# Four graph layers on one core: inputs laid out ahead of the launch, first-level difference filters, a new order of the pieces

## The chip, the cores and the metric

One NeuronCore of a Trainium2 chip runs the whole program. The time is that of one execution on the device, in microseconds (us). The engines are TensorE (PE: matmuls and transposes into PSUM banks), VectorE (DVE), ScalarE (ACT), GpSimd (POOL) and SyncE (SP, which here only issues DMAs). Each runs its own instruction stream in order; semaphores join them.

## The reference, cut to what matters

64 graphs of 128 nodes with 128 features go through four layers, each followed by a residual addition and a layer norm.

```python
# layer 0, per graph: a conv branch, a message branch with exp(-distance) * adj, a GRU gate
xc = x.T;  h = relu(bn1(conv1(xc)))                 # 1 tap
x_conv = relu(bn2(conv17(h)) + xc).T                # 17 taps along the nodes
A = exp(-dist(x @ w_se.T + b_se)) * adj
x_nmp = A @ relu(x @ w_msg.T + b_msg)
gi, gh = concat(x_conv, x_nmp) @ w_ih.T + b_ih, x @ w_hh.T + b_hh
r, z = sigmoid(gi_r + gh_r), sigmoid(gi_z + gh_z);  n = tanh(gi_n + r * gh_n)
x = layernorm(x + (1 - z) * n + z * x)
# layer 1: graph attention, 4 heads, leaky relu logits masked by adj, softmax, @ h
# layer 2: dot-product attention, 8 heads, masked by adj, softmax, @ v, @ Wo + bo
# layer 3: sigmoid(s1[:, None] + s2[None, :]) * adj, rows normalised, @ h
# x = layernorm(x + layer(x)) after each
```

`adj` is symmetric, and the node mask is all ones.

## The kernel before, in words

Four graphs are a quad, and 16 quads run through a software pipeline. Each engine has a list of named pieces (ORDERS, L64) of the form (piece, how many quads behind, further arguments). `run` (L334) walks steps t = 0, 1, 2, ... and emits each engine's list once per step, a piece (name, 5, ...) for quad t - 5; nothing else sets the order. So within one step TensorE works on the first layer of one quad and on the later layers of older quads. The banks are fixed: A, B and C hold the first layer, D the second (`l1_...`), F, G and H the third (`l2_...`), I the last (`l3_...`).

Ahead of the loop stands a prologue. SP, ScalarE and GpSimd issue some 36 DMAs for weights and vectors; TensorE transposes the 17 taps, the gate weights and other matrices (L553 to L565); VectorE and ScalarE copy them out of PSUM, and VectorE works out scales, the product of W1 with a, tap sums and constants (L1100 to L1157). Pieces start when all that is done.

For each quad SP loads x and adj as they lie in memory (L376, L377; four runs of 512 bytes per partition) into single buffers. TensorE transposes both (L543 into banks A and B), ScalarE copies x0T out (L918), VectorE adjT (L1196), and makes the mask (L1200). SP's load of the next quad waits until both transposes and the mask are done.

The conv with 17 taps is worked out with differences. h is kept as even and odd nodes. `l0_sum` (L633) takes 9 filters of 256 columns on the odd half with sums of neighbouring taps. The rest, `l0_conv` (L658), stands on a second level of differences: GpSimd makes `hd` (L509, L510: even minus odd) and from it `dd` (L516, L518), and TensorE runs 26 filters of 128 columns, 17 into bank C and 9 into bank A. VectorE puts the result together (L1219, twice L1230, L1233).

Every float32 matmul of TensorE is two records in the trace, a float32 transpose and a bfloat16 matmul one. The third layer's q and k go out to DRAM in three bfloat16 parts and come back stacked (`l2_parts`, `l2_fetch`); the negative row maxima take the same way (`l2_rows`: transpose L793, copy L1053, write L413, read L417), and `l2_weights` (L804) needs them.

## Time and profile before

| | us |
|---|---|
| median of 3 timed runs | 1025.37 (1023.94 to 1028.61) |
| the profiled execution | 1020.12 |
| its span | 1018.2 |
| TensorE busy | 866.4 (85%) |
| VectorE busy | 640.8 (63%) |
| ScalarE busy | 594.9 (58%) |
| GpSimd busy | 291.6 (29%) |

Busy time of TensorE counts the tail of each matmul, so the distance from the start of one group to the start of the next is the better measure of what it costs. In the timeline each row is a merged group: its start, how long it was busy, engine, line, output bank <- inputs, shape, count, and in brackets how long the engine had been idle before it and what it waited for.

### The profile page before, as it was taken

The numbers are of one execution on the slowest core, as the hardware profiler recorded it, in microseconds if no ns is written. First come the engines' busy times: TensorE is split into PE (matmuls) and PEld (weight loads), VectorE is DVE, ScalarE is ACT, GpSimd is POOL, SyncE is SP. The second block draws the span as 40 slices with busy tenths as digits, with TensorE's granted clock in tenths as the row PEclk, the third lists the DMA queues.
The fourth block names the chain that finished last, engine by engine and source line by source line (L and its number), as shares of the span: only waits on it lengthen the run. The fifth ranks groups of instructions, "written<-read, shape, count | busy, mean of one in ns | idle before, by whom it ended". The sixth has DMA issues, their size and how long they took to land.

```text
span 1018.2 us, 19426 instructions
## 1 busy us (share of the span) xinstructions
PE 866.4 (85%) x6774; PEld 616.4 (61%) x6774; DVE 640.8 (63%) x1936; ACT 594.9 (58%) x1625; POOL 291.6 (29%) x367
## 2 busy tenths in 40 slices
PE   3878889989898989898999999898989897766442
PEld 3645647576666767675757676666767675544232
DVE  3243455464958586777777685859595766755544
ACT  2245656666666766766767676766667665743221
POOL 5120413050515142332424140505151421331010
PEclk8999898999999999999999999999999998888685
DMA  4000021112121212122221221121212021212100
GB/s 123 21 22 1 24 87 50 60 61 64 59 69 58 81 57 74 65 64 67 62 68 61 67 66 55 48 79 58 81 57 84 34 69 49 60 57 84 45 11 21
DMA packets 63239, 59.16 MB, mean 58 GB/s; under 512 B 5250, under 2 KB 55639, under 8 KB 62967
## 3 DMA queue, kind: packets, MB, share of 16 engines
q1 hardware_dynamic: 62358, 57.26, 17.6%
q8 instruction: 54, 0.88, 0.4%
q0 software_dynamic: 304, 0.66, 0.3%
q14 instruction: 43, 0.34, 0.1%
q10 hardware_dynamic: 480, 0.01, 0.0%
HBM read 40.74 MB, written 17.17 MB: 57 GB/s over the span
## 4 chain that ended last, share of the span: by engine, by line
PE 60%; DVE 23%; issue 7%; ACT 3%; POOL 2%; DMA 2%; SPq 1%; DVEq 0%; POOLq 0%; ACTq 0%
PE bankC L658 6%; PE bankB L633 4%; PE bankA L658 4%; DVE x L1175 3%; DVE stats L1164 2%; PE bankH L818 2%; PE bankD L543 2%; PE bankI L871 2%; PE bankB L612 2%; PE bankF L759 2%; PE bankH L543 2%; POOL rstd L483 2%; PE bankA L681 2%; PE bankG L760 2%; PE bankF L804 2%
## 5 line engine op out<-in xcount | busy, mean ns | idle before, releaser
L481 POOL TENSOR_SCALAR ve<-mv 128x4 f32<-128x4 f32 x64 | 20.6, 321 | 497.4 <-DVE mv L1169 496.2
L994 ACT ACTIVATE p<-zl,nm 128x128 f32<-128x128 f32 x244 | 94.6, 396 | 24.5 <-DVE nm L1268 24.4
L984 ACT ACTIVATE zl<-bankD,h1e 128x128 f32<-128x128 f32 x244 | 69.4, 368 | 35.1 <-PE bankD L725 32.5
L658 PE MATMUL bankC<-dd,w2T 128*128 128x128 f32 x544 | 78.3, 279 | 0.0
L633 PE MATMUL bankB<-h,tap2T 128*128 128x256 f32 x256 | 77.0, 399 | 0.7 <-ACT ea L936 0.7
L658 PEld LDWEIGHTS bankC<-dd,w2T 128*128 128x128 f32 x544 | 69.1, 189 | 4.1 <-issue 3.0
L483 POOL TENSOR_TENSOR rstd<-ve,half 128x4 f32<-128x4 f32 x64 | 68.3, 1067 | 5.3
L502 POOL TENSOR_TENSOR pieces<-rest,pieces 128x512 bf16<-128x512 f32 x32 | 36.4, 1158 | 80.7 <-ACT pieces L1047 80.7
L1290 DVE TENSOR_REDUCE nm<-bankF 128x4 f32<-128x512 f32 x64 | 44.0, 687 | 20.8 <-PE bankF L784 19.3
L1268 DVE TENSOR_REDUCE nm<-zl 128x4 f32<-128x512 f32 x61 | 41.5, 680 | 20.3 <-ACT zl L984 20.2
L994 ACT ACTIVATION_READ_ACCUMULATOR p<-zl,nm 128x1 f32 x244 | 47.5, 195 | 0.0
L1290 DVE TENSOR_REDUCE nm<-bankG 128x4 f32<-128x512 f32 x64 | 43.8, 685 | 3.7 <-PE bankG L784 3.7
L497 POOL TENSOR_TENSOR rest<-qf,pieces 128x512 f32<-128x512 f32 x32 | 40.4, 1282 | 15.1 <-ACT pieces L1042 15.1
L1239 DVE TENSOR_SCALAR r1T<-rT 128x512 f32<-128x512 f32 x16 | 6.8, 427 | 58.1 <-ACT rT L951 58.1
L1069 ACT ACTIVATE o2T<-bankH 128x128 f32<-128x128 f32 x61 | 16.9, 278 | 43.7 <-PE bankH L543 42.2
L525 POOL TENSOR_TENSOR aT<-ea,adjT 128x512 f32<-128x512 f32 x16 | 20.3, 1269 | 77.1 <-ACT ea L936 77.1
L633 PEld LDWEIGHTS bankB<-h,tap2T 128*128 128x128 f32 x256 | 40.7, 190 | 2.3 <-ACT ea L936 0.9
L1164 DVE BATCH_NORM_STATS2 stats<-y 128x6 f32<-128x128 f32 x192 | 41.6, 279 | 0.6
L1299 DVE RECIPROCAL rc<-bankH 128x8 f32<-128x8 f32 x61 | 12.5, 205 | 46.0 <-PE bankH L543 45.9
L782 PE MATMUL bankF<-mask,ident 128*128 128x512 bf16 x64 | 24.9, 388 | 18.4 <-DVE nm L1290 9.7
L871 PE MATMUL bankI<-h3x,w2raw 128*128 128x129 f32 x128 | 25.4, 330 | 17.7 <-DVE y L1359 9.6
L1001 ACT ACTIVATE p1T<-bankD 128x512 f32<-128x512 f32 x61 | 35.8, 587 | 7.3 <-PE bankD L543 7.3
(353 smaller groups left out, 2478.0 us busy)
## 6 DMA issues: line engine op xcount, KB each, us to landing
turn_qk<-pieces SPq DMA_DIRECT2D x32, 384.0 KB, 3.1
kst<-turn_qk SPq DMA_DIRECT2D x64, 192.0 KB
qst<-turn_qk SPq DMA_DIRECT2D x64, 192.0 KB
x<-in_x SPq DMA_DIRECT2D x16, 256.0 KB, 3.0
adj<-in_adj SPq DMA_DIRECT2D x16, 256.0 KB, 3.4
out<-res SPq DMA_DIRECT2D x16, 256.0 KB, 3.6
kst<-turn_qk SPq DMA_DIRECT2D x32, 64.0 KB
qst<-turn_qk SPq DMA_DIRECT2D x32, 64.0 KB
```

The source lines that it names most:

```text
L483: g_.tensor_tensor(rstd[i][:, :], ve[i][:, :], half[:, :], ALU.pow).then_inc(rstd_r[i], 1)
L497: g_.tensor_tensor(rest[:, side, :, :], qf[:, side, :, :], pieces3[:, side, 0, :, :], ALU.subtract).then_inc(S["rest_r"], 1)
L502: g_.tensor_tensor(pieces3[:, side, 2, :, :], rest[:, side, :, :], pieces3[:, side, 1, :, :], ALU.subtract).then_inc(S["part2_r"], 1)
L543: return nc.tensor.transpose(o, i, ident[0:size, 0:size])
L633: last = mm(both, weights, h1[:, 1, :, j:j + HALF], start=j == 0, stop=j == PAIRS)
L658: last = mm(dst, weights, moving, start=b == 0, stop=b == last_b)
L871: last = mm(u3[:, g, :], att3[:, 2 * pair + g, :], h3x[:, 2 * pair + g, :], start=True, stop=True)
L984: last = a_(zls[lane(q, g)][:, h, :], bank1(q, g)[:, h, :], ACT.Prelu, bias=e1[:, g, h:h + 1], alpha=SLOPE)
L994: last = a_(p1s[lane(q, g)][:, h, :], zls[lane(q, g)][:, h, :], ACT.Exp, bias=nm1[:, g, h:h + 1], accum_out=den1[:, g, h:h + 1])
L1164: last = v.bn_stats(stats[i][:, g, :], src[:, g, :])
L1268: v.tensor_reduce(nm1[:, g, :], zls[lane(q, g)][:, :, :], AX.X, ALU.max, negate=True).then_inc(S["nm1_r"], 1)
L1290: v.tensor_reduce(nm2[:, H2 * (g // 2) + 4 * i:H2 * (g // 2) + 4 * i + 4, g % 2], (bF, bG)[i][:, :, :], AX.X, ALU.max, negate=True).then_i ...
```

## The change

The host side of `kernel()` hands over x and adj as (feature or column, graph, node), the taps, gates, the identity and two packs `early` and `late` ready for use, with the head order of q and k and the broadcasts done. The output comes as (node, graph, feature) and is turned on the host. The prologue's transposes and copies are gone; the one-time products that stay (`taps_once`, `first_layer_once`, `l3_weights_once`, `third_layer_once`) stand inside the first quad's pieces and wait for their own DMA.

x is loaded straight into x0T, now two buffers deep, and adj straight into the ring adjT, now 7 deep instead of 6. The conv uses `hd` alone: 9 filters of 256 columns on hd[0] and 8 on hd[1], both into bank C, and VectorE adds them once. The order lists of all five engines are new. The masks' matmuls swap their operands between the maxima and the weights, as adj now arrives transposed.

```diff
-RING = 6
+RING = 7
...
     "PE": [
-        ("l2_weights", 5, 0, 0), ("l0_conv", 2, 17), ("l2_weights", 5, 0, 1), ("l1_turn", 3, 1),
...
+        ("l2_weights", 5, 2, 0), ("l0_conv", 2, 12), ("l2_weights", 5, 2, 1), ("l1_logits", 3, 3),
...
     "SP": [
-        ("l0_transposes", 0), ("l2_fetch", 4, 1), ("l2_rows", 4), ("l2_parts", 3), ("l3_close", 7),
-        ("l2_fetch", 3, 0),
+        ("l0_transposes", 1), ("l2_fetch", 5, 1), ("l2_rows", 5), ("l2_parts", 4), ("l3_close", 8),
+        ("l2_fetch", 4, 0),
     ],
...
+EARLY = dict(vectors=20, b_se=1, w_se=128, b_msg=128, conv1=128, msg=128)
+LATE = dict(W1=128 + 2 * H1, Wq=128, Wk=128, Wv=128, Wo=128, a=2 * H1 * D1, bo=128, b3=128, W3T=130, W3=128, att_b=1, nodes=GRAPHS)
-        x0 = sb("x0", [128, QUAD, 128])
-        adj0 = sb("adj0", [128, QUAD, 128])
-        x0T = sb("x0T", [128, QUAD, 128])
+        x0T = sb("x0T", [128, 2 * QUAD, 128])
...
             def l0_transposes(q):          # SP
-                if later(q):
-                    sp.wait_ge(S["x0T_ps"], nth(q, 1, 0))
-                    sp.wait_ge(S["adj0T_ps"], nth(q, 1, 0))
-                    sp.wait_ge(S["mask_r"], nth(q, 1, 0))
-                sp.dma_start(x0[:, :, :], quad_of("x", q * QUAD)).then_inc(S["x0_in"], 16)
-                sp.dma_start(adj0[:, :, :], quad_of("adj", q * QUAD)).then_inc(S["adj0_in"], 16)
+                if q >= 2:
+                    sp.wait_ge(S["y0_r"], nth(q - 2, 1, 1))
+                sp.dma_start(x0(q), ins["x"][:, q * QUAD:q * QUAD + QUAD, :]).then_inc(S["x_odd_in" if q % 2 else "x_even_in"], 16)
+                if q >= RING:
+                    sp.wait_ge(S["att3_r"], nth(q - RING, 1, 1))
+                sp.dma_start(adjT[:, place(q):place(q, QUAD), :], ins["adj"][:, q * QUAD:q * QUAD + QUAD, :]).then_inc(S["adj_odd_in" if q % 2 else "adj_even_in"], 16)
+                if q == 0:
+                    sp.dma_start(w2T[:, :, :], ins["taps"]).then_inc(S["taps_in"], 16)
+                    sp.dma_start(gateT[:, :, :], ins["gates"]).then_inc(S["gates_in"], 16)
+                    sp.dma_start(late[:, :], ins["late"]).then_inc(S["late_in"], 16)
...
             def l0_messages(q):            # GpSimd
-                gp.wait_ge(S["hd_r"], nth(q, 2, 2))
...

...
             def l0_conv(q, k):             # TensorE
-                weights = w2T[:, 4 * b + 2 * f + s, :]
-                moving = dd[:, f, s, :, b:b + QUARTER]
-                last = mm(dst, weights, moving, start=b == 0, stop=b == last_b)
+                if k <= PAIRS:
+                    last = mm(even, w2T[:, 2 * k, :], hd[:, 0, :, k:k + HALF], start=k == 0, stop=k == PAIRS)
                 else:
+                    j = k - PAIRS - 1
+                    last = mm(odd, w2T[:, 2 * j + 1, :], hd[:, 1, :, j:j + HALF], start=j == 0, stop=j == PAIRS - 1)
...
             def l0_adj(q):                 # VectorE
-                v.tensor_copy(adjT[:, place(q):place(q, QUAD), :], bB[:, :, :]).then_inc(S["adj0T_r"], 1)
...
             def l0_msg(q):
+                if q == 0:
+                    taps_once()
+                    first_layer_once()
...
             def l0_xc(q):
-                for f in range(2):
-                    v.scalar_tensor_tensor(quarters[:, :, f, :], sums, sc[:, SC2:SC2 + 1],
-                                           quarters[:, :, f, :], ALU.mult, ALU.add).then_inc(S["xt_r"], 1)
+                v.scalar_tensor_tensor(xcb2, bC[:, :, :].rearrange("p g n -> p (g n)").rearrange("p (s g i) -> p g i s", s=2, g=QUAD),
+                                       sc[:, SC2:SC2 + 1], xcb2, ALU.mult, ALU.add).then_inc(S["xcb_r"], 1)
```

First place, TensorE from the end of the gates of one quad to the transposes of the first layer's y (bank C) and of x1 (bank D), in the middle of the run. `p`, `o`, `u2s` and `o1s` are what the later layers of older quads turn. Before:

```order
L682 MATMUL bankA<-xcT,gateT 128x512
L851 MATMUL bankI<-w3e,x3T 128x130 x2
L543 MATMUL bankD<-ident,p 128x128 x4
L543 MATMUL bankH<-ident,u2s 128x128 x2
L543 MATMUL bankA<-ident,x 128x128 x4
L543 MATMUL bankB<-ident,adj 128x128 x4
L543 MATMUL bankH<-ident,o 128x128
L741 MATMUL bankD<-p1T,h1e 32x128 x4
L851 MATMUL bankI<-w3e,x3T 128x130 x2
L543 MATMUL bankD<-ident,o1s 128x128 x4
L818 MATMUL bankH<-w2raw,v2x 32x128 x8
L543 MATMUL bankC<-ident,yT 128x128 x4
```

And in the changed kernel, the same stretch:

```order
L602 MATMUL bankA<-xcT,gateT 128x512
L743 MATMUL bankH<-p2T_even,v2x 32x128 x8
L501 MATMUL bankI<-ident,x 128x128 x4
L501 MATMUL bankH<-ident,u2s 128x128 x2
L501 MATMUL bankD<-ident,p 128x128 x4
L501 MATMUL bankH<-ident,o 128x128
L666 MATMUL bankD<-p1T,h1e 32x128 x4
L778 MATMUL bankI<-late,x3T 128x130 x2
L743 MATMUL bankH<-loan,v2x 32x128 x8
L501 MATMUL bankD<-ident,o1s 128x128 x4
L501 MATMUL bankC<-ident,yT 128x128 x4
```

The eight transposes of x and adj left, one of the two l3_values moved behind the bank C transposes, and an l2_output and the transposes of x3 came in behind the gates.

Second place, TensorE from the transpose of the row maxima to the first l2_weights of the same quad. Before:

```order
L793 MATMUL bankH<-ident,nm 96x128
L871 MATMUL bankI<-h3x,w2raw 128x129 x2
L633 MATMUL bankB<-h,tap2T 128x256
L658 MATMUL bankC<-dd,w2T 128x128 x3
L741 MATMUL bankD<-p1T,h1e 32x128 x4
L658 MATMUL bankC<-dd,w2T 128x128 x3
L871 MATMUL bankI<-h3x,w2raw 128x129 x2
L658 MATMUL bankC<-dd,w2T 128x128 x4
L723 MATMUL bankD<-mask,ident 128x512
L725 MATMUL bankD<-ejT,sel 128x128 x4
L658 MATMUL bankC<-dd,w2T 128x128 x4
L633 MATMUL bankB<-h,w2T 128x256
```

(the next row is L804, the first l2_weights). In the changed kernel, with L729 as the first l2_weights:

```order
L573 MATMUL bankC<-hd,w2T 128x256 x2
L501 MATMUL bankD<-ident,p 128x128 x4
L573 MATMUL bankC<-hd,w2T 128x256
L798 MATMUL bankI<-h3x,loan 128x129 x2
L666 MATMUL bankD<-p1T,h1e 32x128 x4
L573 MATMUL bankC<-hd,w2T 128x256
L648 MATMUL bankD<-ident,mask 128x512
L650 MATMUL bankD<-ejT,sel 128x128 x4
L573 MATMUL bankC<-hd,w2T 128x256 x2
L576 MATMUL bankC<-hd,w2T 128x256
L798 MATMUL bankI<-h3x,loan 128x129 x2
L576 MATMUL bankC<-hd,w2T 128x256
```

Fourteen quarter filters and two conv sums stood between the two; now it is eight half filters and one turn more, and six conv filters and the last sum stand behind the first l2_weights.

## Rows read from the trace of the kernel before

**Rows 1.** The page: span, and busy time, share and instructions of TensorE and others.
```profile
span 1018.2 us, 19426 instructions
PE 866.4 (85%) x6774; PEld 616.4 (61%) x6774; DVE 640.8 (63%) x1936; ACT 594.9 (58%) x1625; POOL 291.6 (29%) x367
```
**Rows 2.** Busy time by stretch: length, engines' busy us (instructions), granted clock, DMA share, GB/s.
```profile
500.00:600.00 100.00, 94.28 (x776) 66.97 (x773) 73.00 (x219) 66.03 (x176) 31.89 (x40) 1.00 0.22 69
```
**Rows 3.** TensorE's timeline over one period; then L598's durations, first and last start.
```profile
525.25 1.02 PE L598 MATMUL bankA<-x0T,w2T 128*128 128x512 f32 x2
...
529.40 0.33 PE L543 MATMUL bankH<-ident,o 128*128 128x128 f32 x1 [0.24 <-DVE o L1301]
530.67 0.66 PE L543 MATMUL bankD<-ident,x 128*128 128x128 f32 x4 [0.95 <-DVE x L1175]
...
546.68 0.39 PE L782 MATMUL bankF<-mask,ident 128*128 128x512 bf16 x1 [0.51 <-DVE nm L1290]
...
579.39 1.02 PE L598 MATMUL bankA<-x0T,w2T 128*128 128x512 f32 x2
...
L598 PE MATMUL bankA<-x0T,w2T x32: 592/595/1222, 25.8 to 796.4; 128*128 128x512 f32 x32
```
**Rows 4.** TensorE's timeline: transposes of x, a sum filter, four quarter filters, what follows.
```profile
521.43 0.63 PE L543 MATMUL bankA<-ident,x 128*128 128x128 f32 x4
521.90 0.60 PE L543 MATMUL bankB<-ident,adj 128*128 128x128 f32 x4
...
550.35 0.60 PE L633 MATMUL bankB<-h,tap2T 128*128 128x256 f32 x2
550.79 0.83 PE L658 MATMUL bankC<-dd,w2T 128*128 128x128 f32 x6
...
553.12 1.06 PE L658 MATMUL bankC<-dd,w2T 128*128 128x128 f32 x8
554.02 0.38 PE L723 MATMUL bankD<-mask,ident 128*128 128x512 bf16 x1
```
**Rows 5.** VectorE's groups by line: busy us, mean ns, idle before and its releaser.
```profile
L1230 DVE SCALAR_TENSOR_TENSOR xcb<-bankA,sc,xcb 128x256 f32<-128x256 f32 x32 | 14.0, 483 | 13.1 <-PE bankA L658 13.1
...
L1196 DVE COPY adjT<-bankB 128x512 f32<-128x512 f32 x16 | 10.9, 683 | 2.3 <-PE bankB L543 2.3
```
**Rows 6.** First 30 us: DMA rate in 40 slices, issues (KB, us to landing), TensorE's timeline.
```profile
GB/s 0 0 152 162 406 395 381 318 379 354 140 246 283 276 304 231 98 44 0 0 0 0 0 0 0 0 0 0 0 0 0 0 0 0 0 0 0 55 208 341
...
x<-in_x SPq DMA_DIRECT2D x2, 256.0 KB, 4.5
...
x<-in_x SPq DMA_DIRECT2D x16, 256.0 KB, 3.0
...
9.64 1.11 PE L543 MATMUL bankA<-ident,w2raw 128*128 128x128 f32 x4 [9.64 <-DMA maskraw<-in_nodemask]
...
25.84 2.08 PE L598 MATMUL bankA<-x0T,w2T 128*128 128x512 f32 x2
...
33.95 2.22 PE L633 MATMUL bankB<-h,tap2T 128*128 128x256 f32 x9 [0.69 <-ACT ea L936]
```
**Rows 7.** Timelines of TensorE and VectorE from the last gate matmul to the transposes of yT.
```profile
519.46 1.02 PE L682 MATMUL bankA<-xcT,gateT 128*128 128x512 f32 x2
...
520.60 0.69 DVE L1247 SCALAR_TENSOR_TENSOR uT<-tT,bankA 128x512 f32<-128x512 f32 x1 [2.77 <-PE bankA L682]
...
524.75 0.66 PE L543 MATMUL bankC<-ident,yT 128*128 128x128 f32 x4
```
**Rows 8.** Timelines of TensorE and SP's queue: the row maxima's way out and back.
```profile
549.79 0.22 PE L793 MATMUL bankH<-ident,nm 128*96 128x128 bf16 x1
...
550.40 0.30 SPq L413 DMA_DIRECT2D turn_nm<-nm2T  x1
...
553.11 0.24 SPq L417 DMA_DIRECT2D qst<-turn_nm  x1
...
555.84 0.38 PE L804 MATMUL bankF<-ident,mask 128*128 128x512 bf16 x1
```

More of the change, by code:

```diff
@@ L604, in l0_messages @@
                 for g in graphs:
-                    last = mm(bA[:, g, :], x0T[:, g, :], w2T[:, 18, :], start=True, stop=True)
+                    last = mm(bA[:, g, :], x0(q)[:, g, :], early[:, column(EARLY, "msg")], start=True, stop=True)
                 last.then_inc(S["msg_ps"], 1)
@@ L907, in _ @@
[L907 to L918 removed]
+            act.dma_start(ident[:, :], ins["ident"]).then_inc(S["ident_in"], 16)
@@ L1402, with get, wide, heads_last @@
     from concourse.bass_utils import run_bass_kernel_spmd
+    def get(name):
+        return np.asarray(inputs[name])
+    def wide(name):
+        return np.broadcast_to(get(name).reshape(1, -1), (128, get(name).size))
+    def heads_last(a):
+        return a.reshape(*a.shape[:-1], H2, D2).swapaxes(-1, -2).reshape(a.shape)
+    gnn, gates = "L0_gnn_", []
+    vectors = [get(gnn + n) for n in ("bn1_g", "bn1_b", "bn1_m", "bn1_v", "bn2_g", "bn2_b", "bn2_m", "bn2_v")]
+    vectors += list(get(gnn + "b_ih").reshape(3, 128)) + list(get(gnn + "b_hh").reshape(3, 128))
@@ new lines @@
+    vectors += [heads_last(get("L2_gnn_bq")), heads_last(get("L2_gnn_bk")), get("L2_gnn_bv"), get("L3_gnn_b"), get("L3_gnn_a1"), get("L3_gnn_a2")]
+    w_se, b_se = np.zeros((128, 128), np.float32), np.zeros((128, 1), np.float32)
+    for at in (0, 32):
+        w_se[:, at:at + 3] = get(gnn + "w_se").T
+        b_se[at:at + 3, 0] = get(gnn + "b_se")
+    early = dict(vectors=np.stack(vectors, 1), b_se=b_se, w_se=w_se, b_msg=wide(gnn + "b_msg"),
+                 conv1=get(gnn + "conv1_w")[:, :, 0].T, msg=get(gnn + "w_msg").T)
@@ new lines @@
+    late = dict(W1=np.pad(get("L1_gnn_W"), ((0, 0), (0, 2 * H1))), Wq=heads_last(get("L2_gnn_Wq")), Wk=heads_last(get("L2_gnn_Wk")),
+                Wv=get("L2_gnn_Wv"), Wo=get("L2_gnn_Wo"), a=wide("L1_gnn_a"), bo=wide("L2_gnn_bo"), b3=wide("L3_gnn_b"),
+                W3T=np.pad(get("L3_gnn_W").T, ((0, 0), (0, 2))), W3=get("L3_gnn_W"), att_b=wide("L3_gnn_att_b"), nodes=get("nodemask").T)
+    for c in range(3):
+        gates += [get(gnn + "w_ih")[128 * c:128 * c + 128, 128 * b:128 * b + 128].T for b in range(2)]
@@ L1404 @@
+    for c in range(3):
+        gates.append(get(gnn + "w_hh")[128 * c:128 * c + 128].T)
+    laid = dict(x=get("x").transpose(2, 0, 1), adj=get("adj").transpose(2, 0, 1), taps=get(gnn + "conv2_w").transpose(1, 2, 0),
+                gates=np.stack(gates, 1), ident=np.eye(128, dtype=np.float32), early=np.concatenate([early[n] for n in EARLY], 1), late=np.concatenate([late[n] for n in LATE], 1))
     nc = bacc.Bacc("TRN2", target_bir_lowering=False, num_devices=1)
     arrays, ins = {}, {}
-    for name in INS:
-        a = np.ascontiguousarray(inputs[name])
-        if a.ndim == 0:
-            a = a.reshape(1)
+    for name, a in laid.items():
+        a = np.ascontiguousarray(a)
```

354 lines of the change are left out of this document (115 added, 239 removed), and 76 rows, old and new, of the table ORDERS.

## Prediction

> **What bounds the kernel now.** I read the page's totals first, then the busy time by stretch, then TensorE's instructions in time, and only then the other engines. The page [rows 1] gives TensorE 866 of 1018 us; no other engine has more than 641. In the middle of the run one 100 us stretch shows TensorE busy for 94.28 us at a granted clock of 1.00 [rows 2], the upper of its two levels, 2.4 GHz. So in the middle the period of one quad (four graphs; 16 quads in all) is TensorE's own work plus its waits. The first-layer projection L598 starts at 525.25 and again at 579.39 [rows 3]: a period of 54.14 us. Inside it there are six waits, of which the first, the longest and the last stand in rows 3; with the three between them (0.49, 0.49, 0.20 us) they make 2.88 us. They all hang on chains between TensorE's pieces: the normalised x1 (0.95), the second layer's output (0.24), the maxima (0.51). The two ends of the run are different: nothing of the network starts before 25.84 us [rows 6], and after the last conv the rest waits on chains of short steps.
>
> So the change has three prices: the time to the first projection, TensorE's work per quad (times 16), and TensorE's waits per quad. The 15 periods between the first projection, 25.8 us, and the last, 796.4 [rows 3], take 770.6 us; with 54.14 for a full one, 12 full ones leave 121 us for the three of the fill, so I count the waits 12 times.
>
> **Prologue.** Before, the first transposes wait for all weights and start at 9.64 us; then come the turned weights, the packed vectors and a chain on VectorE, and the first projection starts at 25.84 [rows 6]. The change drops all of it: weights arrive as they are used, and the projection needs only `early` (267 KB), the first x (256 KB) and the identity. What remains is their arrival. The DMA rate in the first 30 us reaches 406 GB/s, and the first x loads took 4.5 us from issue to landing (median of two, so near what two crowded loads cost) [rows 6]. `early` is issued where the first DMA of SP stood and x half a microsecond behind it, near 1.3 us. The bounds: 4.3 us, with the 3.0 us that the x loads take in the median of all 16 [rows 6], and 9.64 us, where all the weights had landed before. I take 5.5, since it is the crowded row that looks most like this one: 1.3 + 4.5 is 5.8, less a little, as only one load stands ahead.
> The Trainium skill (DMA: Bandwidth & Descriptors, "Anatomy of one DMA") puts a DMA at about 2.0 us fixed plus its bytes at 436 GB/s. By that page the two loads would be there at about 1.3 + 2.0 + 1.2 = 4.5 us, and the gain would be 1 us larger than I take; the 4.5 us of [rows 6] for one 256 KB load are slower than the page's 2.6 us, so I keep the row.
> From the projection to the first conv sum the trace needs 33.95 - 25.84 = 8.1 us [rows 6], through h, s, the distances and the exponential. None of these changes, so the first sum moves from 33.95 to 13.6. Three new guards could come later than that: the taps (1.1 MB, behind 0.8 MB: at some 380 GB/s, the level of five slices of that row, they are there near 7 to 8 us), the addition of tap pairs on VectorE (moved behind the first messages, it ends near 13.5), and the first layer's product with `a`, behind the whole `late` pack (3.2 MB in all, some 10 us of transfer, so 12 to 13 us; needed much later). Term: **-20.3 us**, between -16 (x at 9.6) and -21.5.
>
> **TensorE per quad.** Removed: the transposes of x and adj; those of x stand from 521.43 to 521.90 [rows 4], and adj's are as many of the same shape, 0.94 us for both. Changed: 26 quarter filters of 128 columns become 17 half filters of 256. A run of four quarter filters (eight records) lasts from 553.12 to 554.02 [rows 4], 0.225 each. One half filter of the same shape as the new ones (L633, the sum filter, two records) lasts from 550.35 to 550.79, 0.44. So 17 x 0.44 - 26 x 0.225 = 7.48 - 5.85 = +1.63 us. The second level of differences bought its columns back on TensorE, and the change gives that up. Net +0.69 us per quad, **+11 us** over 16. The swap of which operand of the mask's matmul stands and which moves costs nothing that rows show: both forms are in the kernel already with the same 128 by 512 shape. Bounds: +9 (if single filters between other pieces lose their small gaps) and +13.
>
> **What goes from the other engines.** VectorE: the copy of adjT (0.68) and two quarter additions (2 x 0.483) [rows 5]; one addition of 512 columns stays. ScalarE loses one 512-column copy, GpSimd the second differences. In the middle none of this is on the path: all three engines idle there. In the first two quads the first layer is the path itself, and there the additions after the conv (0.9) and the part of the adjT copy between y and the statistics (0.3) do lie on it: **-2.4 us** for two quads. Zero is the other bound.
>
> **Waits.** I walked the new rows from the end of the gates (L682 issued 519.46, 0.86 us long) with the old durations. Before, u is ready 0.7 us after it is taken up at 520.60, n and the four VectorE steps follow, and L543 into bankC starts at 524.75 [rows 7], 4.43 us after the gates, with no wait: the work between just fills it, 0.94 us of it the transposes that now go. In the new order the fill there is 3.65 us of old durations, and ScalarE takes a second-layer copy ahead of n, so y comes at about 4.6: a new wait of **0.95**. It is split over small waits ahead of the turn of o and l1_output. From there to the transposes of x1 the fill is the same 3.97 us, but VectorE no longer copies adjT and takes l3_values(1) later: the path shrinks from 5.92 to about 5.6, **-0.35**. Behind x1 the old order waits 0.49 + 0.49 + 0.20; the new one puts l2_close, the distances, l3_rows and conv sums between each producer and its user, and my walk leaves 0.1: **-1.1**. Among the maxima l3_weights (on VectorE in the middle of them) moves behind them: **-0.25** of 0.51. Sum -0.75 per quad; such a walk misses small waits, so I take -0.6, times 12 = **-7 us**. Bounds: -1.2 and +1.0 per quad, -14 and +12 us.
>
> SP keeps its order of pieces; each load of x and adj still stands ahead of the fetch of k and q, but it now waits for the y of two quads earlier, which lies a step back, instead of for the mask of the quad before, and the fetches behind can only start earlier. Nobody waited for those in the middle, so this is worth nothing, and I give the drain zero, between -3 and +3 us, since no first-layer work is in it and what it waits for is a chain through the same pieces.
>
> **The sum.** -20.3 + 11 - 2.4 - 7 = -18.7 us. The profiled execution took 1020.1 us (its span 1018.2 [rows 1]) and so would take 1001. It lay 5.3 us under the median of the three timed runs, 1025.4, and I carry the difference over to that: **1007 us**. The forecast's own range is 998 to 1015.
>
> **Rivals.**
> *The waits eat the gain.* The filler that goes (0.94 us) stood exactly where the chain of y just fitted [rows 7]; the first-layer chain, p1's turn and o's turn all end there in the new order. For it: the new wait of 0.95 that I found; against it: three old waits have filler now. If the old 2.88 remain and 0.95 is added, the waits cost +11 instead of -7: 1025, no change.
> *The waits nearly vanish.* The new order has more TensorE work to put between steps. If only 1.0 of the 2.88 remains, -23 instead of -7: 991. For it: nothing in rows 3 is longer than 0.95; against: the chains behind y and x1 (4.4 and 5.6 us) have 3.65 and 3.97 us of filler, which by itself leaves 2.4.
> *Slower than before: the row maxima come late.* They go out through DRAM and back before l2_weights can start. Before, 549.79 to 555.84 lie between the transpose of the maxima and the first l2_weights, 6.05 us, and the trip is write at 550.40, read issued 553.11, then its landing [rows 8]: little or nothing to spare. In the new order two sums and fourteen quarter filters are gone from between, one turn (0.45, the transposes' shape) and eight half filters are new: 5.98 us by [rows 4]. But l2_weights now stands ahead of six conv filters, sum 8 and the gates, and ScalarE takes l1_exp(0) and l1_leaky(1) ahead of the copy of the maxima. If the landing is 2 us late, each full quad waits 2 us there with all this behind it, 24 us: 1007 + 24 = 1031. It decides from 2.0 us of lateness on: 18.7 us of gain and 5 more, over 12 quads. My walk leaves 1.5 us of slack on ScalarE.
> *The change does not do what it says:* the first projection waits for everything on the queue (9.6 us) and the first sum for the taps: -16 in place of -20.3, 1011, inside the forecast.
>
> **Chances.** Forecast 0.60; waits eat the gain 0.15; waits vanish 0.13; slower 0.12. A measurement of this kernel tells about 0.5% (5 us) from no change. The first and third are faster; of the "eaten" case, which spreads around 1025, I put most on no change: faster 0.75, same 0.13, slower 0.12. The range goes down to 992, near the case of vanished waits, and up to 1024, which leaves out the slower case and about half of the eaten one.
>
> **What would show it.** The first conv sum near 13.6 us in the new trace (right) or near 18 (a load or guard late). The period between two projections: 54.14 + 0.69 - 0.6 = 54.2 us; 55 and more means that the waits ate it, 52.5 that they vanished. A wait of about 1 us in all between the gates and the transposes of yT, about 1.6 before the transposes of x1 with that of o, and almost none before the distances and l2_transposes. TensorE's busy time rises by some 10 us. No wait at the first l2_weights; one there of 2 us is the slower case. A run under 992 or over 1024 would say that a step above is missing, most likely in the drain, to which I gave nothing.

## The result, and the profile after

| | median us | executions | ratio to before |
|---|---|---|---|
| before | 1024.65 (1022.84 to 1028.61) | 4 | |
| changed | 979.75 (978.19 to 983.03) | 4 | 0.9561 [0.9523, 0.9599] |

45 us faster; the forecast was 1007, the range 992 to 1024. The gain was more than twice the 18.7 us of the sum. The page of the changed kernel, against [rows 1]:

```profile
span 981.3 us, 18336 instructions
PE 862.3 (88%) x6326; PEld 598.0 (61%) x6326; DVE 601.0 (61%) x1872; ACT 580.6 (59%) x1601; POOL 253.5 (26%) x307
```

Busy time of TensorE fell by 4 us where I expected 10 more, and the span by 36.9. The same 100 us as in [rows 2] (length; busy us of TensorE, its loads, VectorE, ScalarE, GpSimd; granted clock; DMA share; GB/s):

```profile
500.00:600.00 100.00, 97.28 (x751) 69.09 (x749) 69.17 (x220) 69.70 (x195) 30.50 (x36) 1.00 0.21 69
```

One period on TensorE in the changed kernel, against [rows 3, 7, 8]: projection, every wait that the timeline shows, the way of the row maxima, the transposes of x1 and yT.

```profile
498.70 1.02 PE L527 MATMUL bankA<-x0T,early 128*128 128x512 f32 x2
...
502.36 0.33 PE L501 MATMUL bankH<-ident,o 128*128 128x128 f32 x1 [1.12 <-DVE o L1171]
...
503.64 0.66 PE L501 MATMUL bankD<-ident,x 128*128 128x128 f32 x4
...
521.38 0.22 PE L718 MATMUL bankH<-ident,nm 128*96 128x128 bf16 x1
...
527.36 0.38 PE L729 MATMUL bankF<-mask,ident 128*128 128x512 bf16 x1
...
548.02 0.33 PE L501 MATMUL bankH<-ident,o 128*128 128x128 f32 x1 [0.19 <-DVE o L1171]
548.54 0.43 PE L666 MATMUL bankD<-p1T,h1e 128*32 128x128 f32 x8 [0.19 <-ACT p1T L901]
...
550.61 0.60 PE L501 MATMUL bankC<-ident,yT 128*128 128x128 f32 x4
551.04 1.02 PE L527 MATMUL bankA<-x0T,early 128*128 128x512 f32 x2
```

The period is 52.34 us, not 54.2. Three waits, 1.50 us, stand where there were six with 2.87. There is none at the first l2_weights: 5.98 us behind the transpose of the maxima, as worked out.

**Where the 36.9 us of span come from.** First projection 25.84 to 4.56: -21.3. By the fourth projection (148.16 to 133.76) only -14.4 is left. The twelve periods from there to the last projection take 626.64 us instead of 647.85: -21.2. Behind the last projection: -1.3. The medians lie 44.9 apart, since the profiled execution of before was fast among its own (1020.1 against 1024.65) and that of after the slowest of its four (983.0 against 979.75).

**A ledger of one period.** The brackets of the timeline are not all of the waiting, so I took each stretch between two marks and subtracted the work in it: pieces times a fast steady pace of their shape in the traces (0.109 us a float32 transpose, 0.435 a half filter, 0.222 a quarter filter, 0.86 a 512-column float32 matmul, 0.22 for four 128-column bfloat16 ones, and so on). What is left over, in us, with what the brackets show in parentheses:

| stretch | before | changed | forecast change | measured |
|---|---|---|---|---|
| gates end to yT | 0.69 (0) | 1.57 (0.38) | +0.95 | +0.88 |
| yT to x1 transposes | 2.12 (1.19) | 1.55 (1.12) | -0.35 | -0.57 |
| x1 to first maxima | 1.88 (1.18) | 0.43 (0) | -1.1 | -1.45 |
| maxima to their transpose | 1.29 (0.50) | 0.30 (0) | -0.25 | -1.0 |
| to first l2_weights | 0.36 (0) | 0.36 (0) | 0 | 0 |
| l2_weights to gates end | 0.99 (0) | 0.55 (0) | none | -0.44 |
| all | 7.33 (2.87) | 4.77 (1.50) | -0.75 | -2.56 |

Work: 46.82 before, 47.57 after, +0.75, where the prediction had +0.69. So TensorE's work came out as forecast, and the waits did not.

The last column of differences is firmer than the levels. With the very fastest spacing anywhere in the traces (0.431 for a half filter, 0.217 for a quarter filter) the totals read 8.06 and 5.43, the difference -2.63. And not all that is left over is waiting: behind a piece with 32-column weights (p1T, p2T) the next one starts about 0.17 us late in both kernels. So the levels hold more than waiting, and depend on the paces; the fall does not. The brackets alone fell by 1.37.

The start of the changed kernel, against [rows 6]; first TensorE, then ScalarE, VectorE and GpSimd:

```profile
4.56 2.05 PE L527 MATMUL bankA<-x0T,early 128*128 128x512 f32 x2 [4.56 <-DMA x0T<-in_x]
...
12.85 2.05 PE L542 MATMUL bankB<-sbm,sa 67*128 67x128 f32 x8 [2.39 <-DVE sbm L1078]
...
15.68 6.01 PE L562 MATMUL bankB<-h,tap2T 128*128 128x256 f32 x14 [0.78 <-ACT ea L836]
...
6.71 1.28 ACT L822 ACT_TABLE_LOAD   x1 [6.71 <-PE bankA L527]
8.01 1.24 ACT L822 ACTIVATE h<-bankA,sc 128x512 f32<-128x512 f32 x1
...
10.42 1.36 DVE L1077 TENSOR_SCALAR sbm<-sa 3x512 f32<-3x512 f32 x1 [3.62 <-ACT sa L830]
...
13.81 1.22 DVE L1018 TENSOR_TENSOR tap2T<-w2T 128x1024 f32<-128x1024 f32 x1
...
8.00 3.51 POOL L439 MEMSET kst<- 115x4096 bf16 x1
```

From the projection to the first sum 11.1 us pass where I took over 8.1: the load of ScalarE's function table stands on the path now, sbm takes 1.36 us beside a GpSimd memset (0.38 in the median of its 16), the distances run at half pace (2.05 for what took 1.13 before). Then the fourteen records of the sum take 6.0 us, against 3.3 before: +2.7. From start to start they are 0.43 us apart here and 0.22 before.

### The profile page after: what moved, and what is told of

Its sections match the earlier page's. It is cut to its first block, busy times and chain, and to the rows that moved or that the text cites. A ratio compares the mean times of both kernels' runs of the same rounds, so it can differ in the third digit from the quotient of the medians.

```text
span 981.3 us, 18336 instructions
## 1 busy us (share of the span) xinstructions
PE 862.3 (88%) x6326; PEld 598.0 (61%) x6326; DVE 601.0 (61%) x1872; ACT 580.6 (59%) x1601; POOL 253.5 (26%) x307
## 4 chain that ended last, share of the span: by engine, by line
PE 74%; DVE 15%; ACT 4%; issue 4%; DMA 2%; SPq 1%; POOL 0%; DVEq 0%; POOLq 0%; ACTq 0%
PE bankB L562 7%; PE bankC L573 7%; PE bankC L576 6%; PE bankD L501 3%; PE bankH L743 3%; PE bankH L501 2%; PE bankI L798 2%; DVE x L1052 2%; PE bankB L542 2%; PE bankF L729 2%; PE bankF L684 2%; PE bankA L587 2%; PE bankD L624 2%; DVE stats L1041 2%; PE bankG L729 2%
## 5 line engine op out<-in xcount | busy, mean ns | idle before, releaser
L446 POOL TENSOR_SCALAR ve<-mv 128x4 f32<-128x4 f32 x64 | 15.9, 248 | 529.9 <-DVE mv L1046 529.9
L573 PE MATMUL bankC<-hd,w2T 128*128 128x256 f32 x288 | 82.4, 393 | 0.0
L1169 DVE RECIPROCAL rc<-bankH 128x8 f32<-128x8 f32 x61 | 12.6, 206 | 103.8 <-PE bankH L501 103.7
L576 PE MATMUL bankC<-hd,w2T 128*128 128x256 f32 x256 | 69.0, 386 | 0.0
L573 PEld LDWEIGHTS bankC<-hd,w2T 128*128 128x128 f32 x288 | 47.5, 189 | 7.6 <-issue 3.0
L562 PEld LDWEIGHTS bankB<-h,tap2T 128*128 128x128 f32 x256 | 45.4, 200 | 7.3 <-issue 1.6
L576 PEld LDWEIGHTS bankC<-hd,w2T 128*128 128x128 f32 x256 | 44.2, 189 | 4.6 <-issue 0.4
L463 POOL TENSOR_TENSOR rest<-qf,pieces 128x512 f32<-128x512 f32 x32 | 36.4, 1157 | 28.3 <-ACT pieces L942 28.3
L798 PE MATMUL bankI<-h3x,loan 128*128 128x129 f32 x128 | 25.0, 326 | 20.0 <-DVE loan L1211 12.2
L501 PE MATMUL bankH<-ident,o 128*128 128x128 f32 x61 | 18.6, 305 | 25.0 <-DVE o L1171 25.0
L965 ACT ACTIVATE u2s<-bankH 128x256 f32<-128x256 f32 x61 | 23.4, 383 | 28.7 <-PE bankH L743 28.7
```

What stands on the lines that cost most here:

```text
L501: return nc.tensor.transpose(o, i, ident[0:size, 0:size])
L562: last = mm(both, weights, h1[:, 1, :, j:j + HALF], start=j == 0, stop=j == PAIRS)
L573: last = mm(even, w2T[:, 2 * k, :], hd[:, 0, :, k:k + HALF], start=k == 0, stop=k == PAIRS)
L576: last = mm(odd, w2T[:, 2 * j + 1, :], hd[:, 1, :, j:j + HALF], start=j == 0, stop=j == PAIRS - 1)
L798: last = mm(u3[:, g, :], att3[:, 2 * pair + g, :], h3x[:, 2 * pair + g, :], start=True, stop=True)
```

## The experiments

Medians; each ratio is to the kernel before in the same series, and the period is read from the one profiled execution. The median of before lay between 1022.8 and 1026.7 us in the five series, so a difference of 2 or 3 us between medians of different series shows nothing.

| run | us | ratio | period |
|---|---|---|---|
| old_order | 1025.64 | 1.0018 [0.9999, 1.0037] | 55.50 |
| transposes | 996.11 | 0.9729 [0.9704, 0.9753] | 53.43 |
| quarters | 978.65 | 0.9569 [0.9552, 0.9587] | 52.01 |
| warm | 980.75 | 0.9586 [0.9571, 0.96] | 52.34 |
| order_alone | 1009.63 | 0.9846 [0.979, 0.9902] | 53.05 |
| third_back | 994.43 | 0.9713 [0.9681, 0.9745] | 53.39 |
| quarters_early | 982.62 | 0.9599 [0.9561, 0.9637] | 52.16 |
| fill_back2 | 1057.14 | 1.0287 [1.0254, 1.0319] | 57.70 |
| sums_back | 997.94 | 0.9742 [0.9717, 0.9766] | 53.69 |
| chain_cut | 968.10 | 0.9416 [0.9384, 0.9448] | 51.23 |
| short_close | 968.63 | 0.9425 [0.9394, 0.9456] | 51.87 |
| early_start | 980.05 | 0.9536 [0.95, 0.9572] | 52.34 |
| split_start | 980.26 | 0.9557 [0.9538, 0.9577] | 52.34 |
| both | 955.55 | 0.9312 [0.9289, 0.9334] | 50.75 |
| all_three | 951.97 | 0.9278 [0.9257, 0.9299] | 50.75 |

**old_order.** The changed kernel with before's lists for TensorE, VectorE, ScalarE and GpSimd; the 17 half filters are spread over the places of the 26 quarter filters.

```diff
     "PE": [
-        ("l2_weights", 5, 2, 0), ("l0_conv", 2, 12), ("l2_weights", 5, 2, 1), ("l1_logits", 3, 3),
+        ("l2_weights", 5, 0, 0), ("l2_weights", 5, 0, 1), ("l1_turn", 3, 1), ("l2_weights", 5, 1, 0),
```

> The changed kernel with the order lists of the kernel before on TensorE, VectorE, ScalarE and GpSimd: x and adj have no transposes any more, and of the 26 places of the quarter filters 17 keep a half filter, evenly spread. Theory O (the gain in the middle is the new order, which gives each wait more work to stand beside): the period between two projections goes from 52.34 back to about 54.4 us, the old waits (2.9 us, and 0.9 us of short waits that the tails of matmuls hide in the busy time) come back, and the time is 980 + 2.3 x 12 = 1005 to 1010 us. Theory D (the gain is the lighter data path: no copies of x0T and adjT, no second differences, loads that nobody waits for; the order is worth little): period at most 53 us and 980 to 990 us.

1025.6: the whole gain is gone, more than either theory gave. Its work per period is the 47.57 us of the changed kernel, instruction for instruction; its waits are 7.93 by the same ledger. Among its brackets are three that before had too, in front of the two transposes of x and the fifth maxima matmul:

```profile
472.11 0.66 PE L493 MATMUL bankD<-ident,x 128*128 128x128 f32 x4 [0.95 <-DVE x L1044]
...
475.89 0.66 PE L493 MATMUL bankH<-ident,x 128*128 128x128 f32 x4 [0.43 <-DVE x L1044]
...
488.13 0.39 PE L699 MATMUL bankF<-ident,mask 128*128 128x512 bf16 x1 [0.52 <-DVE nm L1152]
```

With the new filters and loads the order is worth 3.16 us a period (55.50 to 52.34). In the old order the new content costs 1.35 us (54.15 to 55.50). The old order does not profit from the transposes that left: from the gates' end to yT it takes 4.43 us with 2.87 of work, as before with 3.74.

**transposes.** x and adj turned on TensorE again, in the new order.

```diff
-        ("l2_output_back", 5, 2), ("l1_turn", 3, 3),
+        ("l2_output_back", 5, 2), ("l0_transposes", 1), ("l1_turn", 3, 3),
```

> The changed kernel with x and adj transposed on TensorE again: the host gives them as (node, graph, column), SP loads single staging buffers and waits for both transposes and the mask, ScalarE copies x0T and VectorE adjT out of PSUM. The pieces stand where they stood before (after l2_output_back of graph 2; first on ScalarE). Theory O: the eight transposes add their own 0.91 us, of which a part fills the wait that the order leaves behind the gates: period 52.9 to 53.3 us, time 988 to 996 us with 2 us more in the prologue. Theory D: the copies and the loads that wait bring 1.5 to 2 us of waits on top: period over 54.5 us and 1010 us or more.

996.1, period +1.09, a little above the range of theory O: all of it in the gates-to-yT stretch (4.89 to 5.98), the others the same to 0.01. The 0.88 us cost more than themselves although that stretch had 1.57 of waits: they stand ahead of p1's turn, and what TensorE waits for there starts with that turn.

```profile
507.07 0.43 PE L668 MATMUL bankD<-p1T,h1e 128*32 128x128 f32 x8 [0.58 <-ACT p1T L909]
...
509.38 0.60 PE L496 MATMUL bankC<-ident,yT 128*128 128x128 f32 x4
...
507.48 0.69 DVE L1137 SCALAR_TENSOR_TENSOR yT<-tT,r1T 128x512 f32<-128x512 f32 x1
```

VectorE has y at 508.17, 1.2 us before TensorE turns it. So the prediction's picture of these transposes as filler for y was wrong for the new order.

**quarters.** Second differences and 26 quarter filters, in the new order.

```diff
-                    last = mm(even, w2T[:, 2 * k, :], hd[:, 0, :, k:k + HALF], start=k == 0, stop=k == PAIRS)
...
+                    moving = dd[:, f, s, :, b:b + QUARTER]
```

> The changed kernel with the second differences back: GpSimd makes dd again, TensorE runs 26 quarter filters in the 17 places of the new order (one or two in each), VectorE adds three times, and ScalarE's copy of xn stands earlier, ahead of the row maxima, since bank A is needed for the last nine filters. Theory O: TensorE's stream alone sets the period, the half filters cost 1.42 us a quad more than the quarter ones did, so the period falls to 50.9 to 51.3 us and the time to 957 to 965 us. Theory D: the work that comes back on VectorE and GpSimd (1.0 and 1.6 us a quad) brings waits back, the period stays at 52.3 us or more and the time at 978 us or more.

978.65, no gain: theory D's number, though its period of 52.3 or more is not reached. The work is 1.6 us less (45.95), the waits are 1.3 more: a new one at the gates (0.81 in the bracket), behind VectorE's third addition and xcT.

```profile
484.45 1.10 PE L606 MATMUL bankA<-x0T,gateT 128*128 128x512 f32 x2 [0.81 <-ACT xcT L863]
...
481.88 0.88 DVE L1127 SCALAR_TENSOR_TENSOR xcb<-bankA,sc,xcb 128x256 f32<-128x256 f32 x2 [0.31 <-PE bankA L595]
...
482.80 0.75 DVE L1130 SCALAR_TENSOR_TENSOR xcb<-bankC,sc,xcb 128x512 f32<-128x512 f32 x1
```

**order_alone.** Before with the new lists.

> The kernel before with the new order lists alone (transposes of x and adj and the quarter filters stay, as do its prologue and its loads). If the parts of the change were independent, the order, worth 42 us of span with the new filters, would be worth as much here: 985 us or less. By the runs with one part undone they are not: the transposes cost 1.09 us of a period in the new order, the quarter filters give back 0.33 of 1.44, so the period should be 52.34 + 1.09 - 0.33 = 53.1 against 54.15, and the kernel take 1008 to 1013 us.

1009.6, period 53.05 where 53.1 was worked out. The four executions spread from 1000.6 to 1012.2, and the profiled one is the fastest, so the ratio is loose: whether the gain exceeds 2% stays unclear. With the runs above the periods make a square: the order is worth 3.16 us a period with the new filters and loads, 1.10 without them. The trace of this run shows a wait at the gates (0.80), as in quarters, and one at p1's turn (0.58), as in transposes.

**third_back.** l3_weights among the maxima on VectorE.

```diff
-        ("l2_maximum", 4, 3), ("l1_logits", 2, 0),
+        ("l2_maximum", 4, 3), ("l3_weights", 6), ("l1_logits", 2, 0),
```

> The changed kernel with one piece of VectorE moved back: the last layer's weights (two instructions of 512 columns, both operands in SBUF) stand among the row maxima again, behind the fourth, as before. In the old trace the two took 1.20 and 1.53 us there, beside a GpSimd subtraction of 2.72 us; in the new one 0.69 each, with GpSimd idle. Theory P (the two engines get in each other's way): they take 2.4 to 2.8 us again, the maxima behind them come late, the stretch from the first maxima matmul to the transpose of the maxima grows from 8.58 by 0.7 to 1.0 us, and the kernel takes 988 to 992 us. Theory of the prediction (only their place counts, 0.25 us a quad): 982 to 984 us.

994.4, period +1.05, the stretch of the maxima 8.58 to 9.62, no other changed. The size is theory P's, its mechanism is not. The two instructions beside GpSimd in before, and in this run:

```profile
542.67 1.20 DVE L1339 SCALAR_TENSOR_TENSOR th<-th,w2raw 128x512 f32<-128x512 f32 x1
543.90 1.53 DVE L1341 SCALAR_TENSOR_TENSOR w2raw<-th,adjT 128x512 f32<-128x512 f32 x1
...
542.16 2.72 POOL L497 TENSOR_TENSOR rest<-qf,pieces 128x512 f32<-128x512 f32 x2
```

```profile
464.62 2.27 POOL L455 TENSOR_TENSOR rest<-qf,pieces 128x512 f32<-128x512 f32 x2 [0.80 <-ACT pieces L934]
...
466.89 0.68 DVE L1201 SCALAR_TENSOR_TENSOR th<-th,loan 128x512 f32<-128x512 f32 x1
467.61 0.69 DVE L1203 SCALAR_TENSOR_TENSOR loan<-th,adjT 128x512 f32<-128x512 f32 x1
```

GpSimd happened to be done at 466.89, so they took 0.68 each, and 1.37 us of VectorE between the fourth and the fifth maximum were enough. The place counts four times what I gave it. The time is above theory P's 988 to 992.

**quarters_early.** Quarter filters, the last of them ahead of one l2_weights and one l1_logits.

> The changed kernel with second differences and 26 quarter filters, and in addition the last conv pieces of TensorE ahead of one l2_weights and one l1_logits (0.87 us of work now between conv and gates). In the run with quarter filters and the order untouched, the gates waited 0.81 us (1.0 with the tail) for xcT, since VectorE adds three times behind the conv instead of once. Theory C (that chain ate the shorter filters): the wait at the gates is gone or under 0.2 us, the period goes from 52.01 to 51.1 or 51.3, the kernel takes 966 to 971 us. Rival (the pieces moved back make the exponentials of the third layer late, and the wait stands there): 976 to 980 us.

982.6: the rival, and above its 976 to 980. The wait at the gates went, and another, 0.68 us, stood at the turn of u2s behind ScalarE's exponentials.

**fill_back2.** Sum filters, distances and transposes of x2 in the old sequence between x1 and the maxima.

```diff
-        ("l1_values", 2, 0), ("l0_distances", 1), ("l3_rows", 6), ("l1_values", 2, 1), ("l0_sum", 1, 0), ("l2_transposes", 3), ...
+        ("l1_values", 2, 0), ("l3_rows", 6), ("l1_values", 2, 1), ("l2_transposes", 3), ("l0_distances", 1), ("l2_project", 3), ...
```

> The changed kernel with the first four sum filters of TensorE behind the second maxima matmul again, as before, and l1_values(1) and the transposes of x2 drawn together as before; only l3_rows stays between the two l1_values. Nothing is added or left out. Theory F (work between a producer and its user takes the waits out): most of the three waits of the old trace come back between the transposes of x1 and the first maxima (they made 1.89 us with the short gaps, 0.44 in the new kernel; 0.44 of the filler stays), 0.9 to 1.3 us a period, and the kernel takes 990 to 996 us. Rival: the filters fill as much behind the maxima as they leave here, 979 to 983 us.

1057.1, a loss of 77 us where 10 to 16 were expected: a miss, and not a test of filler. (A first form of it, fill_back, has no time.) ScalarE's list has the exponential of the distances ahead of the copy of x2T; TensorE now computed the distances behind the transposes of x2, so the projection waited for a detour through both engines:

```profile
498.44 1.42 PE L676 MATMUL bankF<-x2T,late 128*128 128x512 f32 x2 [2.34 <-ACT x2T L905]
```

Behind the wait TensorE runs at half pace for a while: the three matmul groups of the projection take 4.38 us, 2.71 in sums_back below. That is 1.7 of the 5.4 us that a period loses.

**sums_back** is the clean form: the four sums move, nothing else.

> The changed kernel with the first four sum filters of TensorE behind the second maxima matmul, as in the old order, and nothing else moved: l1_values, the distances, l3_rows and the transposes of x2 keep their places. 1.31 us of filler (three filters) leave the stretch between the transposes of x1 and the first maxima. Theory F (filler takes the waits out one for one, beyond the 0.44 us that remain there): the stretch keeps 0.8 to 1.2 us of its length as waits at h1e, x2 or sbm, the period goes to 53.1 or 53.5, the kernel takes 989 to 994 us. Rival (the filters had nothing to fill; ScalarE's and VectorE's own orders took the waits out): no wait there, 979 to 983 us.

Period +1.35; the stretch x1 to maxima waits 1.73 instead of 0.43, so the 1.74 us of filters that left brought 1.30 back. Period and time, 997.9, are above the ranges of theory F.

```profile
521.74 1.12 PE L676 MATMUL bankF<-x2T,late 128*128 128x512 f32 x2 [0.69 <-ACT x2T L905]
```

**chain_cut.** Quarter filters, and VectorE adds bank C before the last nine filters are done.

```diff
             def l0_mix(q):
+                dve.wait_ge(S["c1_ps"], nth(q, 1, 1))
+                v.scalar_tensor_tensor(quarters..., bC..., sc[:, SC2:SC2 + 1], quarters..., ALU.mult, ALU.add).then_inc(S["xm_r"], 1)
```

> The changed kernel with second differences and 26 quarter filters, and VectorE's three additions behind the conv in another order: the sum of bank C, complete nine filters earlier, is added in l0_mix ahead of a second-layer output, so that only the two quarter additions (0.88 us) stand between the last filter and xcT, not 1.63. TensorE's order is untouched. Theory C (the chain behind the conv eats the shorter filters): the wait of 0.81 us at the gates goes, the stretch from the first l2_weights to the end of the gates falls from 18.80 to 17.9 us, the period from 52.01 to 51.0 or 51.2, the kernel takes 965 to 970 us. Rival (another chain stands behind it at the same place, as when the filters were drawn forward): 976 to 980 us.

968.1 and 51.23: theory C. By the medians this is 11 us under quarters, by the ratios 16, as before was slower in this series; the periods give 9. The gates of one quad, without a wait, and the two additions that are left behind the conv:

```profile
580.82 1.10 PE L608 MATMUL bankA<-x0T,gateT 128*128 128x512 f32 x2
...
579.04 0.88 DVE L1134 SCALAR_TENSOR_TENSOR xcb<-bankA,sc,xcb 128x256 f32<-128x256 f32 x2 [0.97 <-PE bankA L595]
```

**short_close.** y in two steps behind n, yT's transposes one piece earlier.

```diff
+                v.tensor_scalar(sT[:, :, :], zT[:, :, :], 0.5, 1.5, ALU.mult, ALU.add).then_inc(S["d_r"], 1)
...
-                v.tensor_tensor(dT[:, :, :], x0(q), nT[:, :, :], ALU.subtract).then_inc(S["d_r"], 1)
-                v.tensor_tensor(sT[:, :, :], x0(q), nT[:, :, :], ALU.add).then_inc(S["sT_r"], 1)
...
+                v.scalar_tensor_tensor(eT[:, :, :], zT[:, :, :], -1.0, nT[:, :, :], ALU.add, ALU.mult).then_inc(S["e_r"], 1)
```

> The changed kernel with y worked out from x(1.5 + z/2) and (z - 1)n: two of VectorE's steps now come before n is there (a third fewer behind it: 2 in place of 4), and TensorE's transposes of yT stand one piece earlier, ahead of the last second-layer output. Same result but for rounding. Theory Y (the chain gates, u, n, y, statistics, x1 bounds the stretch from the gates to the transposes of x1, 10.26 us with 7.1 of work): that stretch falls by 0.9 to 1.2 us, the period to 51.2 or 51.4, the kernel takes 966 to 971 us. Rival (TensorE's own chains of p1 and o set it, y is only level with them): the stretch falls by under 0.4 us, 975 to 980 us.

968.6, in range, by another way than I said. The period fell by 0.47 only; 5.7 us were gained before the fifth projection (185.22 to 179.48), in the quads in which TensorE has little else to do, and 4 behind the last one. A part of the 5.7 may be the clock: 3.0 of them fall in the third period, in which the granted clock reads 0.98 against 0.93 in the changed kernel. That was not separated.

**warm, early_start, split_start.** Blank matmuls in TensorE's gaps (warm); the same, fewer, with ScalarE's table loaded and the taps summed early (early_start); that with GpSimd's memset in eight parts (split_start). From the last two:

```diff
+            a_(blank[:, 512:513], blank[:, 0:1], ACT.Relu).then_inc(S["early_d"], 1)
...
-            const(g_.memset(kst[:, :, :, :, :], 1.0))
+            for i in range(8):
+                part = kst.rearrange("p a b c d -> p (a b c d)")[:, 512 * i:512 * i + 512]
```

> The changed kernel with seven float32 matmuls of 512 columns of zeros into an unused bank, all in the first quad: two before the weights are there, two behind the first projection, two behind the first messages, one behind the first distances. They stand in gaps that TensorE idles through. Theory C (TensorE enters the first conv at 1.2 GHz because it has idled before it: 14 records of the sum filters take 6.0 us, against 3.3 us before): the first sum runs at 2.4 GHz, the second projection comes about 3 us earlier (41 in place of 44.5 us), and the time falls by 2.5 to 4 us. Rival: the slow first sums have another cause, or what is won there is waited away in the fill: less than 1 us of difference.

> The changed kernel with three edits ahead of the first conv sum: ScalarE's table is loaded by a small activation while the DMAs run (1.28 us lay on the path ahead of h), the taps are summed before the messages on VectorE (they had landed at 9.5 us and were summed to 15.0), and matmuls on a blank tile fill TensorE's gaps. Theory S (the start cost 6 us more than I forecast through these): the first sum starts at 12.5 to 13.5 us instead of 15.68 and runs at 0.24 us a record instead of 0.43, the second projection stands at 39 to 41 us instead of 44.5, and the end moves by as much, 3.5 to 5 us: 975 to 977 us. Rival (the gain is lost again in the first quads, which wait for chains of other engines): the second projection gains under 2 us, 978 to 981 us.

> The kernel early_start with GpSimd's one memset of kst (3.50 us, 8.04 to 11.54) cut into eight; the work is the same. In early_start VectorE's sbm began at 9.37 and took 2.45 us, in the changed kernel 10.42 and 1.36: both ended at 11.8, just behind the memset; in the middle of the run it takes 0.41. Theory M (GpSimd's instruction holds VectorE's until it ends): sbm takes under 0.9 us, the distances start at 10.8 to 11.4 instead of 12.89, the first sum at 13.3 to 14.3 instead of 16.03, the second projection near 41 instead of 42.8, and the kernel takes 977 to 979 us. Rival (VectorE waits for the DMA traffic or for ScalarE): sbm still ends near 11.8, 979 to 981 us.

Second projection: 44.47 in the changed kernel, 43.08, 42.78, 39.37 in the three. So warm and early_start miss what their theories gave (41, and 39 to 41), and their medians, 980.75 and 980.05, are the rivals'. VectorE's sbm with the memset whole (early_start), and cut (split_start):

```profile
9.37 2.45 DVE L1093 TENSOR_SCALAR sbm<-sa 3x512 f32<-3x512 f32 x1 [1.77 <-ACT sa L845]
...
8.04 3.50 POOL L440 MEMSET kst<- 115x4096 bf16 x1
```

```profile
9.39 0.71 DVE L1098 TENSOR_SCALAR sbm<-sa 3x512 f32<-3x512 f32 x1 [1.92 <-ACT sa L850]
...
12.90 3.28 PE L580 MATMUL bankB<-h,tap2T 128*128 128x256 f32 x14
```

Theory M holds for sbm: its first part is done 1.7 us earlier than with the memset whole. The sum starts 2.8 us earlier than in the changed kernel and runs at 0.22 us a record. Its time does not hold: 980.26, above 977 to 979. In the profiled executions the span falls by 4.5 (981.3 to 976.8), but these are the slowest of the changed kernel's four and the fastest of this run's; the medians, from different series, show nothing (979.75 and 980.26). **both** and **all_three** ran in one series and differ by the start alone:

> chain_cut and short_close together: quarter filters with the bank C addition ahead, y in two steps behind n, the transposes of yT one piece earlier. Each took 11 to 12 us off alone, at different stretches (first l2_weights to gates; gates to x1T). If they are independent: period 51.23 - 0.47 = 50.8 and 957 to 959 us. Rival (they share the chain through the gates, and the earlier gates only wait again for p1 and o): 963 to 968 us.

> both with the start of split_start (table loaded early, taps summed early, blank matmuls, memset of kst cut in eight). The start is worth what split_start gains over the changed kernel, 1 to 3 us more if nothing else in the first quads is late: 954 to 957 us; rival, the fill absorbs it: 957 to 959 us.

955.55 and 951.97, periods 50.75, both a little under their ranges: chain_cut and short_close add up, and the start is worth 3.6 us in the medians, with intervals that just overlap. all_three beats the changed kernel by 28 us.

## Why the prediction was wrong

**Which step failed.** The term for the waits. It said -0.75 a quad by the walk, shaded to -0.6 because "such a walk misses small waits"; measured -2.56. Over the twelve full periods the miss is 22 us of span. The start fell short by 6 us the other way, which by luck hid a part of it: the argument as a whole missed by 18.4 us. Three errors are in the term:

1. *The brackets were taken for the price.* The walk set out from 2.88 us in brackets; the ledger has 7.33, and of the fall of 2.56 the brackets show 1.37. In the stretch from x1 to the maxima three brackets show 1.18 of 1.88, and the 4.43 us behind the gates, "with no wait" in the prediction, hold 0.69. A bracket starts where the modelled tail of the last matmul ends, and each restart carries about 0.2 us more. The Trainium skill (Perfetto Trace Analysis, "Tensor Engine Instruction (MATMUL, LD_WEIGHTS)") says that the end of a TensorE instruction is an estimate from its size; the trace agrees: a 512-column float32 matmul is shown as busy for 1.02 us while the next one starts 0.86 us behind it.
2. *The maxima.* I gave the move of l3_weights a part of one bracket, -0.25. third_back measured 1.04: a VectorE piece of 1.4 us between two reductions costs TensorE that much.
3. *The sign of "small waits".* Missed waits are missed on both sides. Shading the gain down supposed that the new order alone had hidden ones; the old had more.

The steps for x1 and y were right in kind, with +0.88 for +0.95, -0.57 for -0.35, -1.45 for -1.1; sums_back shows for x1 that the filler does it, 1.30 us for 1.74; transposes shows that y was not the last thing waited for behind the gates.

**The start** was overrated: -20.3 for the prologue and -2.4 for the fill, measured -21.3 at the first projection and, with the work added per quad, -14.4 at the fourth. The step "none of these changes" failed: table load 1.3, sbm about 1, half pace 0.9 on the way to the sum, and 2.7 within it. In split_start, which undoes them, the fourth projection stands at 129.20, 19.0 us ahead of before. The first projection itself stood at 4.56. The Trainium skill (DMA: Bandwidth & Descriptors, "Anatomy of one DMA"), whose 4.5 us the prediction put second, was nearer than the row it kept, 5.5; that section fits DMAs issued by GpSimd, and these two were not.

**TensorE's work** was right by the ledger's paces: +0.75 for +0.69. No run isolates it, and what such work costs depends on where it stands: quarters took 1.6 us of it away and the period fell by 0.33. **The drain**, at nothing, was -1.3. **The rivals:** the row maxima were in time; "waits vanish", with -1.9 in brackets, was the nearest to the truth, and its 991 us was still too high.

**The carried offset** cost the rest. I added the 5.3 us by which the profiled execution lay under its median; after's lay 3.3 above its own. Forecast for that execution 1001.4, measured 983.0: 18.4 of the 27 us are the argument's, 8.6 the offset's.

What stays open: the -0.44 between l2_weights and gates was not traced to a piece, nor why sums_back and third_back lost 2 us more each in the medians (18.2 and 14.7) than twelve times their periods give (16.2 and 12.6); they ran in other series than the changed kernel.

## What to carry to other kernels

Price waits by start-to-start distance less the work between, stretch by stretch, on both sides of a change; here the brackets fell by 1.37 us a period and the ledger by 2.56. Trust the difference more than the level. A shorter computation on the bound engine is worth nothing until the chain behind it is shortened as well (quarters 0.3 us a period, chain_cut 1.1 for the same filters). Before a sequence is moved on one engine, read the other engines' lists for what they do in between (fill_back2).

## What the runs showed of the hardware

**GpSimd holds VectorE.** sbm, 0.38 us in the median, took 1.36 and 2.45 beside the 3.5 us memset, ending each time near 11.8, 0.3 us behind it; with 512-column parts 0.71. The two instructions of l3_weights took 1.20 and 1.53 beside GpSimd's subtractions and 0.68 once they were done. The Trainium skill (SBUF — State Buffer, "SBUF: two separate sides") has VectorE and GpSimd share a port pair that whichever starts first holds for its whole instruction; VectorE needs the pair in a two-port mode, or with two SBUF inputs while GpSimd reads SBUF. By that rule the fix is to cut GpSimd's instruction, not to shorten VectorE's, and split_start agrees.

**The clock record and the pace differ at the start.** In old_order the granted clock reads 1.00 while the sum's records in this slice start 0.43 us apart, as in the changed kernel, where it reads 0.50; in the middle of the run, where it reads 1.00 too, the same records start 0.22 apart. So in the first 20 us the pace of a known shape tells more than the clock. First old_order, then the changed kernel:

```profile
15.00:20.00 5.00, 4.34 (x10) 3.54 (x11) 0.83 (x4) 0.52 (x1) 1.27 (x1) 1.00 0.00 0
```

```profile
15.00:20.00 5.00, 4.32 (x10) 3.54 (x11) 0.85 (x4) 0.54 (x1) 1.27 (x1) 0.50 0.00 0
```

With blank matmuls in the gaps the same fourteen records took less than 6.01 us: 4.66 in warm (the first six at 0.43 apart), 3.56 in early_start, 3.28 in split_start.

**Half pace behind a wait in the middle of the run.** In fill_back2 TensorE stands idle for 2.34 us, up to 498.44; from 499.1 on the granted clock reads its lower level, 1.2 GHz, and the projection takes 4.38 us instead of 2.71:

```profile
500.00:502.00 2.00, 2.00 (x6) 0.98 (x4) 0.89 (x3) 1.29 (x3) 1.92 (x3) 0.50 0.03 8
```

All twelve full periods of fill_back2 have this wait. Behind ten of them the granted clock falls, for 3.4 us or twice that; behind the other two it does not, and these two periods are the short ones, 56.01 us. In the eleven periods behind the first of these it falls once each in before and in old_order, at the same place, behind the shorter waits around x1 and x2, and that period is 0.9 and 1.0 us longer than its neighbours. In the changed kernel it falls in none of those eleven.
